# One contiguous run per partition for the inputs and weights of a decoder layer, with xT and w_dq loaded in one transfer each

## The chip, the cores and the metric

The kernel runs on 8 cores of one Trainium2 chip. Each core computes one batch element of the layer, with its own copy of all weights, and no core talks to another. A time is the device time of the slowest core, in microseconds (us). Before the change the median of 3 timed runs is 165.92 us (165.83 to 166.61).

## The reference

One decoder layer on `x` of shape (8, 512, 256), with three sub-blocks; after each, the block's output is added to its input and normalised over the 256 features.

```
q  = elu(x @ Wq + bq) + 1                      # linear attention, 16 heads of 16
kv = (x @ Wd + bd) @ Wu + bu                   # latent of 64
k  = elu(k) + 1;  context = k^T v;  out = (q context) / (q . sum k)
x  = layernorm(x + out @ Wo + bo)
x  = layernorm(x + softmax_attention(x, ctx) @ Wo2 + bo2)    # keys and values from ctx_1024
x  = layernorm(x + sum over the top 2 of 4 experts of w_e * relu(x Wi^T + lora_e(x)) @ Wo_ffn^T)
```

The change touches only how the inputs and weights lie in device memory, how they are loaded, and the first matmuls (x @ Wd and x @ Wq).

## The kernel before, in words

The kernel is written engine by engine: each of SyncE (SP), GpSimd (POOL), ScalarE (ACT), VectorE (DVE) and TensorE (PE) has its own list of instructions in a fixed order, and semaphores order the lists among each other. There is no planner. Features lie on the 128 partitions in C = 2 chunks, tokens in NT = 4 tiles of 128.

**Loading.** All loads are issued at the start by two queues. SP (lines 332 to 340) issues xT chunk 0, xT chunk 1, w_u, w_k2, rows, x, w_v2, w_o and w_q2, in this order. ACT (lines 499 to 502) issues w_dq chunk 0, w_dq chunk 1, cols and ctxT, and only then starts its own computing. Each load has a semaphore, and the two chunks of xT and of w_dq have one each. In device memory a weight is a plain (rows, columns) array with row c * 128 + p; partition p receives row p and row 128 + p, two separate runs. Later, SP issues w_o2, loraB and w_ga behind the transfers of the Q parts, and w_i and w_out behind a wait for these to land.

**The first matmuls.** PE first runs seven matmuls on a tile of zeros (`keep_warm(7, 7)`, line 991 is the helper). Then, for each chunk c, it waits for w_dq[c] and xT[c] and adds that chunk's half of x @ Wd into bank 0 (`project_half`, line 976). These are f32 matmuls, and each is two passes in the trace, so four passes of line 976 in all. Four passes of line 970 follow, for the first 128 columns of x @ Wq (`project`). Then, as soon as ACT has copied the latent out (line 530), eight passes with w_u give keys and values (line 1005). Call the start of the first of these the w_u start: everything after it is the same before and after the change.

**What follows.** The linear attention (to about 36 us), the splitting of Q and K into bf16 parts and their stacking by DMA, the softmax attention (to about 115 us), and the experts (to the end). The `keep_warm` helper stands at several places where PE would otherwise idle.

Of the kernel before, what the change touches and what calls it, by code (L numbers as in the profile page):

```python
# [13 lines left out]
P = 128  # L14
# [54 lines left out]
def decoder_layer(nc, d):  # L69
    T, D = d["x"].shape  # L70
    E, R = d["ffn_A"].shape[:2]
    F = d["ffn_WiT"].shape[1]
    RL = d["attn_Wu"].shape[0] - 1
    NT, C, FC = T // P, D // P, F // P
    ER = E * R
# [9 lines left out]

    x_v = d["x"].rearrange("(p j) n -> p j n", j=NT)
    out_v = d["out"].rearrange("(p j) n -> p j n", j=NT)
    xT_v = d["xT"].rearrange("(c p) t -> p c t", p=P)
    c_v = d["ctxT"].rearrange("(c p) t -> p c t", p=P)

    def chunk(m):
        return slice(m * P, (m + 1) * P)
# [5 lines left out]
    with ExitStack() as ctx:  # L98
        def sb(name, shape, dt=F32):
            return ctx.enter_context(nc.sbuf_tensor(name, shape, dt))  # L100

        def sem(name):
            return ctx.enter_context(nc.semaphore(name))
# [14 lines left out]
        w_o2 = sb("w_o2", [P, C, D])  # L118
        w_ga = sb("w_ga", [P, C, GC])
# [5 lines left out]
        bg_row = rows[:, 3 * D:].rearrange("p (j e) -> p j e", e=E)  # L125
        loraB = sb("loraB", [ER, F])
        loraB_part = [sb(f"loraB_part{i}", [ER, F], BF16) for i in range(NSPLIT)]
        lora_k = sb("lora_k", [P, F], BF16)

# [24 lines left out]
        with ExitStack() as early:  # L154
            def sb_early(name, shape, dt=F32):
                return early.enter_context(nc.sbuf_tensor(name, shape, dt))

            w_dq = sb_early("w_dq", [P, C, RL + D])
            w_d, w_q = w_dq[:, :, 0:RL], w_dq[:, :, RL:RL + D]
            w_u = sb_early("w_u", [RL + 1, 2 * D])  # L160
            w_o = sb_early("w_o", [P, C, D])
            w_q2 = sb_early("w_q2", [P, C, D])
            w_k2 = sb_early("w_k2", [P, C, D])
            w_v2 = sb_early("w_v2", [P, C, D])
            x = sb_early("x", [P, NT, D])
            xT = sb_early("xT", [P, C, T])
            x1T = xT
            ctxT = sb_early("ctxT", [P, C, T])
# [14 lines left out]

        w_i = sb("w_i", [P, C * F])
        w_out = sb("w_out", [P, FC * D])
        w_i_part = [sb(f"w_i_part{i}", [P, C * F], F32R) for i in range(2)]
        w_out_part = [sb(f"w_out_part{i}", [P, FC * D], F32R) for i in range(2)]
# [24 lines left out]
        fin = x1  # L212


        xT_in = [sem(f"xT_in{c}") for c in range(C)]
        w_dq_in = [sem(f"w_dq_in{c}") for c in range(C)]
        cols_in = sem("cols_in")
        rows_in = sem("rows_in")
        w_u_in = sem("w_u_in")
# [1 line left out]
        ctxT_in = sem("ctxT_in")  # L221
        w_k2_in = sem("w_k2_in")
        w_o_in = sem("w_o_in")
        w_v2_in = sem("w_v2_in")
        w_q2_in = sem("w_q2_in")
        KS_in = sem("KS_in")
        QS_in = [sem(f"QS_in{c}") for c in range(C)]
        w_o2_in = sem("w_o2_in")
        w_ga_in = sem("w_ga_in")
        loraB_in = sem("loraB_in")  # L230
        lora_in = sem("lora_in")
        w_i_in = sem("w_i_in")
        w_out_in = sem("w_out_in")
# [7 lines left out]
        lat_done, lat_ready = sem("lat_done"), sem("lat_ready")  # L241
# [82 lines left out]
        @block.sync  # L324
        def _(sp):
            def load(dst, src, signal):
                sp.dma_start(dst, src).then_inc(signal, 16)

            def by_chunk(name):
                return d[name].rearrange("(c p) n -> p c n", p=P)  # L330

            for c in range(C):
                load(xT[:, c, :], xT_v[:, c, :], xT_in[c])
            load(w_u[:, :], d["attn_Wu"], w_u_in)
            load(w_k2[:, :, :], by_chunk("xattn_WkT"), w_k2_in)
            load(rows[:, :], d["rows"].partition_broadcast(P), rows_in)
            load(x[:, :, :], x_v, x_in)
            load(w_v2[:, :, :], by_chunk("xattn_WvT"), w_v2_in)
            load(w_o[:, :, :], by_chunk("attn_Wo"), w_o_in)
            load(w_q2[:, :, :], by_chunk("xattn_WqT"), w_q2_in)  # L340


            def stack_K(part, signal):
                sp.wait_ge(signal, C)
                for t in range(NTERM):
                    if K_PART[t] == part:
                        sp.dma_start(KS[t * DH:(t + 1) * DH, :, :], k_part[part][:, :, :]).then_inc(KS_in, 16)

            def stack_Q(c, part, signal, count):
                sp.wait_ge(signal, count)  # L350
                for t in range(NTERM):
                    if Q_PART[t] == part:
                        sp.dma_start(QS[t * DH:(t + 1) * DH, c:H:C, :], q_part[part][:, c, :]).then_inc(QS_in[c], 16)  # L353

            stack_K(0, khi_ready)
            stack_K(1, kmid_ready)
            stack_K(2, klo_ready)
            stack_Q(0, 0, qhi_ready, 1)
            stack_Q(0, 1, qmid_ready, 1)
            stack_Q(0, 2, qlo_ready, 1)  # L360
            stack_Q(1, 0, qhi_ready, 2)
            stack_Q(1, 1, qmid_pool, 1)
            stack_Q(1, 2, qlo_pool, 1)

            load(w_o2[:, :, :], by_chunk("xattn_WoT"), w_o2_in)
            load(loraB[:, :], d["ffn_BT"], loraB_in)
            load(w_ga[:, :, :], by_chunk("ffn_WgA"), w_ga_in)

            sp.wait_ge(QS_in[1], 16 * NTERM)
            sp.wait_ge(mx_free, EARLY)  # L370
            load(w_i[:, :].rearrange("p (c n) -> p c n", c=C), by_chunk("ffn_WiT"), w_i_in)
            load(w_out[:, :].rearrange("p (c n) -> p c n", c=FC), by_chunk("ffn_WoT"), w_out_in)

            for h in range(2):
                sp.wait_ge(ln_even[2], h + 1)
                sp.wait_ge(ln_odd[2], h + 1)
                sp.dma_start(out_v[:, 2 * h:2 * h + 2, :], fin[:, 2 * h:2 * h + 2, :]).then_inc(out_st, 16)
            sp.wait_ge(out_st, 16 * 2)
# [114 lines left out]

        @block.scalar
        def _(act):
            def by_chunk(name):
                return d[name].rearrange("(c p) n -> p c n", p=P)

            for c in range(C):
                act.dma_start(w_dq[:, c, :], by_chunk("attn_Wdq")[:, c, :]).then_inc(w_dq_in[c], 16)  # L500
            act.dma_start(cols[:, :], d["cols"]).then_inc(cols_in, 16)
            act.dma_start(ctxT[:, :, :], c_v).then_inc(ctxT_in, 16)


            act.wait_ge(warm_ready, 1)
# [460 lines left out]
        def _(pe):  # L966
            def project(bank, w, src, cols, done, rows=P):

                for c in range(C):
                    last = nc.tensor.matmul(ps[0:rows, bank, :], w[:, c, cols], src[:, c, :], start=(c == 0),  # L970
                                            stop=(c == C - 1))
                last.then_inc(done, 1)

            def project_half(bank, w, src, cols, c, done, rows=P):

                ins = nc.tensor.matmul(ps[0:rows, bank, :], w[:, c, cols], src[:, c, :], start=(c == 0), stop=(c == C - 1))  # L976
                if c == C - 1:
                    ins.then_inc(done, 1)
# [9 lines left out]
            def keep_warm(bank, n):  # L988

                for _ in range(n):  # L990
                    nc.tensor.matmul(ps[:, bank, :], warm[:, 0:P], warm[:, :], start=True, stop=True)  # L991
# [1 line left out]

            pe.wait_ge(warm_ready, 1)
            keep_warm(7, 7)
            for c in range(C):
                pe.wait_ge(w_dq_in[c], 16)
                pe.wait_ge(xT_in[c], 16)
                project_half(0, w_d, xT, slice(0, RL), c, lat_done, RL)
            project(5, w_q, xT, chunk(0), q_done)  # L1000
            pe.wait_ge(w_u_in, 16)
            pe.wait_ge(lat_ready, 1)
# [374 lines left out]
```

## Time and profile before

| | |
|---|---|
| median of 3 timed runs | 165.92 us (165.83 to 166.61) |
| profiled execution, its slowest core (core 1), first to last instruction | 165.2 us |
| spans of the eight cores in it | 160.5 to 165.2 us |
| busy on core 1: PE, DVE, ACT, POOL | 143.6, 110.3, 72.1, 62.4 us |

The profile page is one execution, on its slowest core. The page has no other time for this execution than its span; the timed runs' median stands 0.7 us above it. Its section on 40 equal slices shows DMA busy in the first four slices (the loads), around slices 8 to 12 and 16 to 20 (the stacking and the expert weights), and at the end. The granted clock of PE stands there in tenths of its full speed.

### The profile page before, as it was taken

How to read it: one execution, taken by the hardware profiler on the slowest of the kernel's cores; microseconds unless marked ns; L12 is line 12 of the kernel's file. 1: busy time of each engine (PE TensorE's matmuls, PEld its weight loads, DVE VectorE, ACT ScalarE, POOL GpSimd, SP SyncE). 2: the span in 40 equal slices, each digit the busy share in tenths (PEclk: the TensorE clock that was granted, in tenths of full speed). 3: DMA queues.
4: the chain of work that ended last, by engine and by line, in shares of the span. 5: the costliest groups of instructions: out<-in, count | busy, mean ns of one | idle time of the engine just before them, and what ended most of it. 6: DMA issues, size and time to landing. Idle time of an engine off the chain costs nothing.

```text
span 165.2 us, 2363 instructions; the slowest of 8 cores (160.5 to 165.2 us)
## 1 busy us (share of the span) xinstructions
PE 143.6 (87%) x869; PEld 74.0 (45%) x869; DVE 110.3 (67%) x253; ACT 72.1 (44%) x100; POOL 62.4 (38%) x73
## 2 busy tenths in 40 slices
PE   6599899999907998997798999999997998999910
PEld 2134566863302433331323333333573995689910
DVE  2064757854826489979788979538457184999891
ACT  3017406533000269774466687976313503655011
POOL 6974300740170007039999300000004600499432
PEclk9999999999995699999779999999999999999997
DMA  5996000899980004979400000000000000000003
GB/s 120 197 309 218 0 0 4 124 121 116 117 95 0 0 0 88 123 138 326 146 18 6 0 0 4 0 0 0 4 2 0 4 0 0 0 0 4 0 0 127
DMA packets 7417, 9.96 MB, mean 60 GB/s; under 512 B 1085, under 2 KB 5181, under 8 KB 7406
## 3 DMA queue, kind: packets, MB, share of 16 engines
q1 hardware_dynamic: 6510, 8.76, 27.7%
q10 hardware_dynamic: 704, 0.86, 2.1%
q0 software_dynamic: 192, 0.20, 0.5%
q8 instruction: 7, 0.11, 0.3%
q14 instruction: 4, 0.03, 0.1%
HBM read 5.94 MB, written 0.52 MB: 39 GB/s over the span
## 4 chain that ended last, share of the span: by engine, by line
PE 63%; DVE 18%; DMA 8%; ACT 3%; SPq 2%; POOL 2%; issue 2%; POOLq 0%; ACTq 0%; DVEq 0%
PE ps L1124 10%; PE ps L1085 8%; PE ps L1112 7%; PE ps L1231 7%; PE ps L1253 6%; DVE nm L767 5%; DMA w_dq<-in_attn_Wdq 4%; DMA QS<-q_part 4%; PE ps L976 3%; PE ps L991 3%; PE ps L970 3%; PE ps L1095 3%; DVE stats L655 3%; SPq L353 2%; PE ps L1149 1%
## 5 line engine op out<-in xcount | busy, mean ns | idle before, releaser
L767 DVE TENSOR_REDUCE nm<-ps 128x1 f32<-128x512 f32 x64 | 42.9, 687 | 13.7 <-PE ps L1085 12.5
L591 ACT ACTIVATE prob<-ps 128x1024 f32<-128x1024 f32 x32 | 32.7, 1024 | 13.3 <-PE ps L1112 12.6
L1085 PE MATMUL ps<-KS,QS 96*128 96x512 bf16 x58 | 23.6, 417 | 6.8 <-DMA QS<-q_part 4.4
L1124 PE MATMUL ps<-prob,V 128*32 128x256 f32 x256 | 20.1, 402 | 0.3 <-DVE O L849 0.3
L1112 PE MATMUL ps<-QS,KS 99*128 99x512 bf16 x64 | 19.7, 389 | 0.0
L411 POOL TENSOR_TENSOR rstd<-vareps,half 128x2 f32<-128x2 f32 x6 | 4.5, 751 | 39.6 <-DVE vareps L661 39.6
L1085 PEld LDWEIGHTS ps<-KS,QS 96*128 96x128 bf16 x58 | 5.7, 100 | 24.8 <-DVE nm L767 14.7
L487 POOL TENSOR_TENSOR hid_part<-prob,hid_part 128x512 fp32r<-128x512 f32 x7 | 11.9, 1736 | 11.5 <-ACT hid_part L516 11.5
L516 ACT ACTIVATE QS<-ps 3x1024 bf16<-3x1024 bf16 x7 | 7.1, 1017 | 20.2 <-PE ps L1095 20.2
L991 PE MATMUL ps<-warm 128*128 128x512 bf16 x41 | 13.7, 460 | 1.3 <-DVE warm L648 1.3
L1253 PE MATMUL ps<-w_out_part,hid_part 128*128 128x256 f32 x96 | 12.5, 289 | 0.0
L1231 PE MATMUL ps<-x2T_part,w_i_part 128*128 128x256 f32 (+1 forms) x72 | 12.5, 327 | 0.0
L1253 PEld LDWEIGHTS ps<-w_out_part,hid_part 128*128 128x128 f32 x96 | 12.0, 189 | 0.3
L1124 PEld LDWEIGHTS ps<-prob,V 128*32 128x32 f32 x256 | 5.6, 109 | 12.3 <-issue 8.1
L1231 PEld LDWEIGHTS ps<-x2T_part,w_i_part 128*128 128x128 f32 x72 | 10.2, 190 | 1.2 <-issue 0.2
L944 DVE TENSOR_TENSOR prob<-prob,O 128x512 f32<-128x512 f32 x8 | 7.8, 974 | 0.3
L1112 PEld LDWEIGHTS ps<-QS,KS 99*128 99x128 bf16 x64 | 5.5, 99 | 5.0 <-issue 1.9
L512 ACT ACTIVATE x<-x,shift,rstd 128x256 f32<-128x256 f32 x4 | 2.4, 600 | 12.0 <-POOL shift L415 12.0
L991 PEld LDWEIGHTS ps<-warm 128*128 128x128 bf16 x41 | 4.4, 112 | 6.8 <-issue 3.5
L401 POOL MEMSET KS<- 3x8192 bf16 x1 | 6.9, 6919 | 0.1
L693 DVE TENSOR_SCALAR headbias<-headmask,cols 128x8 f32<-128x8 f32 x1 | 2.5, 2485 | 6.2 <-DMA cols<-in_cols 6.2
L1095 PE MATMUL ps<-identb,nm_part 128*3 128x128 bf16 x64 | 5.3, 230 | 1.5 <-DVE nm_part L789 1.3
(181 smaller groups left out, 227.3 us busy)
## 6 DMA issues: line engine op xcount, KB each, us to landing
KS<-k_part SPq DMA_DIRECT2D x6, 256.0 KB, 8.3
QS<-q_part SPq DMA_DIRECT2D x12, 128.0 KB, 5.4
w_i<-in_ffn_WiT SPq DMA_DIRECT2D x1, 1024.0 KB, 5.9
w_out<-in_ffn_WoT SPq DMA_DIRECT2D x1, 1024.0 KB, 8.9
xT<-in_xT SPq DMA_DIRECT2D x2, 256.0 KB, 5.3
ctxT<-in_ctxT ACTq DMA_DIRECT2D x1, 512.0 KB, 11.6
x<-in_x SPq DMA_DIRECT2D x1, 512.0 KB, 11.1
out<-x SPq DMA_DIRECT2D x2, 256.0 KB, 2.1
```

The costliest lines, as they stand in the source:

```text
L487: nc.gpsimd.tensor_tensor(hid_part[1][:, f % HID, :], hid[:, f, :], hid_part[0][:, f % HID, :].bitcast(F32), ALU.subtract).then_inc(hid_lo, 1)
L516: return nc.scalar.activation(dst, src, ACT.Copy)
L591: nc.scalar.activation(prob[:, u % PROBS, 2 * i:2 * i + 2, :], ps[:, SC[p % 2]:SC[p % 2] + 2, :], ACT.Exp, scale=SCALE).then_inc(exp_done, 1)
L767: nc.vector.reduce_max(nm[:, g % 2, t, j:j + 1], ps[:, MX[n % 2], :], AX_X, negate=True)\
L944: nc.vector.tensor_tensor(hid[:, f, :], hid[:, f, :], t2[:, f % 2, :], ALU.add).then_inc(h_ready, 1)
L991: nc.tensor.matmul(ps[:, bank, :], warm[:, 0:P], warm[:, :], start=True, stop=True)
L1085: nc.tensor.matmul(ps[:, MX[n % 2], :], QS[0:ROWS, slot(g, j), chunk(t)], KS[0:ROWS, slot(g, j), :], start=True, stop=True).then_inc(mx_do ...
L1095: last = nc.tensor.transpose(ps[ROWS:MROWS, MB, :].bitcast(BF16)[:, a * T + t * P:a * T + (t + 1) * P], nm_part[:, g % 2, t, :, 2 * i + a] ...
L1112: last = nc.tensor.matmul(ps[:, SC[p % 2] + a, :], KS[0:MROWS, head, chunk(kt)], QS[0:MROWS, head, :], start=True, stop=True)
L1124: last = nc.tensor.matmul(ps[32 * j:32 * j + 32, OB, queries], V[:, kt, GH * g + j, :], prob[:, u % PROBS, j, queries], start=(kt == 0 and ...
L1231: nc.tensor.matmul(ps[:, f % Z, ts], w_i_part[w][:, c * F + f * P:c * F + (f + 1) * P], x2T_part[a][:, c, ts], start=(n == 0 and c == 0 an ...
L1253: last = nc.tensor.matmul(ps[:, Z + j // 2, (j % 2) * D:(j % 2 + 1) * D], hid_part[a][:, f % HID, chunk(j)], w_out_part[w][:, f * D:(f + 1 ...
```

## The change

Nine weights, ctxT and xT are rearranged on the host before the launch, so that what partition p needs of them is one contiguous run: an array of rows c * 128 + p becomes an array [128, chunks, columns]. The loads then name these arrays whole. xT is loaded by one instruction instead of two, w_dq too, and each has one semaphore. PE waits for both, and then does both halves of x @ Wd in one go. The order of the issues, the tiles in the on-chip memory, and every other instruction stay as they are.

```diff
-        xT_in = [sem(f"xT_in{c}") for c in range(C)]
-        w_dq_in = [sem(f"w_dq_in{c}") for c in range(C)]
+        xT_in = sem("xT_in")
+        w_dq_in = sem("w_dq_in")
...
-            for c in range(C):
-                load(xT[:, c, :], xT_v[:, c, :], xT_in[c])
+            load(xT[:, :, :], d["xT"], xT_in)
             load(w_u[:, :], d["attn_Wu"], w_u_in)
-            load(w_k2[:, :, :], by_chunk("xattn_WkT"), w_k2_in)
+            load(w_k2[:, :, :], d["xattn_WkT"], w_k2_in)
...
-            load(w_i[:, :].rearrange("p (c n) -> p c n", c=C), by_chunk("ffn_WiT"), w_i_in)
-            load(w_out[:, :].rearrange("p (c n) -> p c n", c=FC), by_chunk("ffn_WoT"), w_out_in)
+            load(w_i[:, :].rearrange("p (c n) -> p c n", c=C), d["ffn_WiT"], w_i_in)
+            load(w_out[:, :].rearrange("p (c n) -> p c n", c=FC), d["ffn_WoT"], w_out_in)
...
-            for c in range(C):
-                act.dma_start(w_dq[:, c, :], by_chunk("attn_Wdq")[:, c, :]).then_inc(w_dq_in[c], 16)
+            act.dma_start(w_dq[:, :, :], d["attn_Wdq"]).then_inc(w_dq_in, 16)
             act.dma_start(cols[:, :], d["cols"]).then_inc(cols_in, 16)
-            act.dma_start(ctxT[:, :, :], c_v).then_inc(ctxT_in, 16)
+            act.dma_start(ctxT[:, :, :], d["ctxT"]).then_inc(ctxT_in, 16)
...
             keep_warm(7, 7)
-            for c in range(C):
-                pe.wait_ge(w_dq_in[c], 16)
-                pe.wait_ge(xT_in[c], 16)
-                project_half(0, w_d, xT, slice(0, RL), c, lat_done, RL)
+            pe.wait_ge(w_dq_in, 16)
+            pe.wait_ge(xT_in, 16)
+            project(0, w_d, xT, slice(0, RL), lat_done, RL)
             project(5, w_q, xT, chunk(0), q_done)
...
+    by_row = lambda w: w.reshape(-1, P, w.shape[1]).swapaxes(0, 1)
+    for n in ("attn_Wdq", "attn_Wo", "xattn_WqT", "xattn_WkT", "xattn_WvT", "xattn_WoT", "ffn_WgA", "ffn_WiT", "ffn_WoT"):
+        shared[n] = by_row(shared[n])
```

## Rows read from the trace of the kernel before

**Rows 1.** Spans of the cores, and mean granted clock of each.

```profile
core 0: 164.5 us, clock 0.940
core 1: 165.2 us, clock 0.962
...
core 4: 164.7 us, clock 0.934
...
core 6: 160.5 us, clock 0.966
```

**Rows 2.** Chain of waits, core 1, first 50 us: start us, us, what.

```profile
1.23 6.82 DMA w_dq<-in_attn_Wdq
```

**Rows 3.** Timeline of PE, core 1: start us, us, engine line, idle before.

```profile
1.25 3.17 PE L991 MATMUL ps<-warm 128*128 128x512 bf16 x7 [1.25 <-DVE warm L648]
...
5.09 1.97 PE L976 MATMUL ps<-xT,w_dq 128*64 128x512 f32 x2 [0.66 <-DMA w_dq<-in_attn_Wdq]
...
8.09 1.97 PE L976 MATMUL ps<-xT,w_dq 128*64 128x512 f32 x2 [1.03 <-DMA w_dq<-in_attn_Wdq]
...
13.09 3.17 PE L1005 MATMUL ps<-w_u,lat 65*128 65x512 f32 x7
```

**Rows 4.** The tile w_dq on core 1: passes, ns min/median/max of one.

```profile
L970 PE MATMUL ps<-xT,w_dq x8: 590/594/1223, 10.0 to 17.8; 128*128 128x512 f32 x8
```

**Rows 5.** Timeline of PE, core 0.

```profile
5.54 1.07 PE L976 MATMUL ps<-xT,w_dq 128*64 128x512 f32 x2 [1.12 <-DMA w_dq<-in_attn_Wdq]
7.81 1.60 PE L976 MATMUL ps<-xT,w_dq 128*64 128x512 f32 x2 [1.19 <-DMA w_dq<-in_attn_Wdq]
...
12.28 1.88 PE L1005 MATMUL ps<-w_u,lat 65*128 65x512 f32 x4
```

**Rows 6.** Two stretches of core 0: busy by engine, granted clock, DMA share, GB/s.

```profile
4.80:8.20 3.40, 1.46 (x3) 0.38 (x4) 0.00 (x0) 0.00 (x0) 3.40 (x1) 1.00 0.75 163
8.20:11.60 3.40, 3.40 (x5) 1.18 (x4) 2.28 (x1) 0.68 (x1) 3.12 (x1) 0.50 0.97 342
```

**Rows 7.** Timeline of PE, core 4.

```profile
4.73 1.88 PE L976 MATMUL ps<-xT,w_dq 128*64 128x512 f32 x2 [0.31 <-DMA w_dq<-in_attn_Wdq]
7.63 1.07 PE L976 MATMUL ps<-xT,w_dq 128*64 128x512 f32 x2 [1.02 <-DMA w_dq<-in_attn_Wdq]
...
10.45 3.60 PE L1005 MATMUL ps<-w_u,lat 65*128 65x512 f32 x8
```

**Rows 8.** Timeline of PE, core 6.

```profile
7.08 1.07 PE L976 MATMUL ps<-xT,w_dq 128*64 128x512 f32 x2 [0.52 <-DMA w_dq<-in_attn_Wdq]
...
9.91 3.60 PE L1005 MATMUL ps<-w_u,lat 65*128 65x512 f32 x8
```

**Rows 9.** Timeline of the two issuing queues, core 1, first 7 us.

```profile
0.80 0.89 ACTq L500 DMA_DIRECT2D w_dq<-in_attn_Wdq  x2
0.80 0.86 SPq L327 DMA_DIRECT2D xT<-in_xT  x2
...
2.20 0.45 ACTq L502 DMA_DIRECT2D ctxT<-in_ctxT  x1
...
3.71 0.78 SPq L327 DMA_DIRECT2D w_v<-in_xattn_WvT  x1
```

**Rows 10.** DMA issues, core 1: count, KB each, median us from issue to landing.

```profile
ctxT<-in_ctxT ACTq DMA_DIRECT2D x1, 512.0 KB, 11.6
...
w_v<-in_xattn_WvT SPq DMA_DIRECT2D x1, 256.0 KB, 11.3
```

**Rows 11.** Timeline of core 1, PE: first uses of ctxT with w_k2, and of w_o.

```profile
20.95 1.02 PE L976 MATMUL ps<-ctxT,w_k 128*128 128x512 f32 x2
...
27.59 3.69 PE L984 MATMUL ps<-w_o,attT 128*128 128x256 f32 x16
```

**Rows 12.** Timeline of SP, core 1: the issue of w_i.

```profile
71.48 0.37 SPq L327 DMA_DIRECT2D w_i<-in_ffn_WiT  x1
```

**Rows 13.** The tile w_i on core 1: its first reader.

```profile
L470 POOL CAST w_i_part<-w_i x4: 602/608/622, 82.6 to 88.4; 128x512 fp32r<-128x512 f32 x4
```

More of the change, by code:

```diff
@@ L71, in decoder_layer @@
     E, R = d["ffn_A"].shape[:2]
-    F = d["ffn_WiT"].shape[1]
+    F = d["ffn_WiT"].shape[2]
     RL = d["attn_Wu"].shape[0] - 1
@@ L87, in decoder_layer @@
     out_v = d["out"].rearrange("(p j) n -> p j n", j=NT)
-    xT_v = d["xT"].rearrange("(c p) t -> p c t", p=P)
-    c_v = d["ctxT"].rearrange("(c p) t -> p c t", p=P)
     def chunk(m):
@@ L327, in load @@
                 sp.dma_start(dst, src).then_inc(signal, 16)
-            def by_chunk(name):
-                return d[name].rearrange("(c p) n -> p c n", p=P)
-            for c in range(C):
-                load(xT[:, c, :], xT_v[:, c, :], xT_in[c])
+            load(xT[:, :, :], d["xT"], xT_in)
             load(w_u[:, :], d["attn_Wu"], w_u_in)
-            load(w_k2[:, :, :], by_chunk("xattn_WkT"), w_k2_in)
+            load(w_k2[:, :, :], d["xattn_WkT"], w_k2_in)
             load(rows[:, :], d["rows"].partition_broadcast(P), rows_in)
             load(x[:, :, :], x_v, x_in)
-            load(w_v2[:, :, :], by_chunk("xattn_WvT"), w_v2_in)
-            load(w_o[:, :, :], by_chunk("attn_Wo"), w_o_in)
-            load(w_q2[:, :, :], by_chunk("xattn_WqT"), w_q2_in)
+            load(w_v2[:, :, :], d["xattn_WvT"], w_v2_in)
+            load(w_o[:, :, :], d["attn_Wo"], w_o_in)
+            load(w_q2[:, :, :], d["xattn_WqT"], w_q2_in)
             def stack_K(part, signal):
@@ L363, in _ @@
             stack_Q(1, 2, qlo_pool, 1)
-            load(w_o2[:, :, :], by_chunk("xattn_WoT"), w_o2_in)
+            load(w_o2[:, :, :], d["xattn_WoT"], w_o2_in)
             load(loraB[:, :], d["ffn_BT"], loraB_in)
-            load(w_ga[:, :, :], by_chunk("ffn_WgA"), w_ga_in)
+            load(w_ga[:, :, :], d["ffn_WgA"], w_ga_in)
             sp.wait_ge(QS_in[1], 16 * NTERM)
             sp.wait_ge(mx_free, EARLY)
-            load(w_i[:, :].rearrange("p (c n) -> p c n", c=C), by_chunk("ffn_WiT"), w_i_in)
-            load(w_out[:, :].rearrange("p (c n) -> p c n", c=FC), by_chunk("ffn_WoT"), w_out_in)
+            load(w_i[:, :].rearrange("p (c n) -> p c n", c=C), d["ffn_WiT"], w_i_in)
+            load(w_out[:, :].rearrange("p (c n) -> p c n", c=FC), d["ffn_WoT"], w_out_in)
             for h in range(2):
@@ L495, in _ @@
         def _(act):
-            def by_chunk(name):
-                return d[name].rearrange("(c p) n -> p c n", p=P)
-            for c in range(C):
-                act.dma_start(w_dq[:, c, :], by_chunk("attn_Wdq")[:, c, :]).then_inc(w_dq_in[c], 16)
+            act.dma_start(w_dq[:, :, :], d["attn_Wdq"]).then_inc(w_dq_in, 16)
             act.dma_start(cols[:, :], d["cols"]).then_inc(cols_in, 16)
-            act.dma_start(ctxT[:, :, :], c_v).then_inc(ctxT_in, 16)
+            act.dma_start(ctxT[:, :, :], d["ctxT"]).then_inc(ctxT_in, 16)
             act.wait_ge(warm_ready, 1)
@@ L1363 @@
     }
-    own = [{"x": x, "xT": x.reshape(P, -1, D).transpose(2, 1, 0).reshape(D, -1), "ctxT": c.T}
+    by_row = lambda w: w.reshape(-1, P, w.shape[1]).swapaxes(0, 1)
+    for n in ("attn_Wdq", "attn_Wo", "xattn_WqT", "xattn_WkT", "xattn_WvT", "xattn_WoT", "ffn_WgA", "ffn_WiT", "ffn_WoT"):
+        shared[n] = by_row(shared[n])
+    own = [{"x": x, "xT": by_row(x.reshape(P, -1, D).transpose(2, 1, 0).reshape(D, -1)), "ctxT": by_row(c.T)}
            for x, c in zip(a["x"], a["ctx_1024"])]
```

## The prediction

> **What bounds the kernel now.** I read the table of cores first: the time is the slowest core's, core 1 with 165.2 us, and cores 4 and 0 are close behind with 164.7 and 164.5, while core 6 needs 160.5 [rows 1]. All cores have the same instructions and shapes, so what separates them is when data arrive and which clock PE is granted. Then the chain of waits: its first long piece is the load of w_dq, 6.82 us up to 8.05 [rows 2]. Nothing but the four passes of w_d, the four of w_q and the w_u passes follows on PE until 13 us, so the first 13 us are bound by the landing of xT and w_dq and then by PE. Last I read PE's own timeline in that stretch, core by core, since the change lies there.
>
> On core 1, PE runs seven matmuls on zeros until 4.42, waits 0.66 us, runs the two passes of chunk 0 from 5.09 (1.97 us), waits 1.03 us, and runs chunk 1 from 8.09; the w_u start is 13.09 [rows 3]. The reader is to see two more things. First, a pass of line 970 takes 590 ns once the stage is under way and 1,223 at its start, and the pairs of line 976 before it take 1.97 us [rows 3, 4]: core 1 does its first passes at about half speed. Second, the cores differ in this. From the start of chunk 1 to the w_u start there are six passes on every core: 5.00 us on core 1 (8.09 to 13.09) and 4.47 on core 0 (7.81 to 12.28), but 2.82 on core 4 (7.63 to 10.45) and 2.83 on core 6 (7.08 to 9.91) [rows 3, 5, 7, 8]. Core 0 shows the reason in its clock: 1.00 (2.4 GHz) up to 8.2, then 0.50 (1.2 GHz) up to 11.6, after PE had waited twice, 1.12 and 1.19 us, for w_dq [rows 5, 6]. Cores 1 and 0, slow here, had waited 0.66 and 1.12 us between the matmuls on zeros and chunk 0; core 4, fast here, only 0.31 [rows 3, 5, 7]. So chunk 0's passes do two things: two of eight passes are done before the last bytes are there, and PE is kept from a long gap.
>
> The Trainium skill, "TensorE: Matmul & The Clock Gate", section "HAM oscillation — how this bites in real kernels", says that a wait for a DMA between stretches of matmuls puts the array back to the low clock, so that the next stretch starts slow. Core 0's row agrees (0.50 after two waits of over 1.1 us). By that rule alone all eight passes would run at the low clock on every core, and the result would be the upper bound below, some 0.7 us above the value I take.
>
> **The change part by part.** Call L the time at which PE can begin with w_d; before, on core 1, that is 5.09 for chunk 0 and 8.09 for chunk 1.
>
> (a) Landing of the merged transfers. The same bytes go in the same order through the same two queues. What goes is one issue on each: half of 0.86 us for xT, half of 0.89 for w_dq [rows 9], so the second half is asked for about 0.45 us earlier. The trace does not show packets twice as long. From below: nothing is gained, or the single completion waits for a straggler, 0.5 us later at worst (half of the 1.0 us by which chunk 1 starts later on core 1 than on core 6 [rows 3, 8]). From above: all lands when chunk 0 did, 8.09 - 5.09 = 3.0 us earlier. I take 0.6, the 0.45 of the issue and a little for fewer packets, as the issue is the nearest row. Then L is 7.0 on core 4, 7.5 on core 1, 7.2 on core 0.
>
> (b) Chunk 0's passes move behind L. On core 1 that puts 1.97 us on the path at the low clock; on core 0, 1.07 [rows 3, 5].
>
> (c) Clock. PE now has nothing from 4.42 to L, 2.6 us or more on each core; no core waited that long before. Eight passes after L cost, from below, 1.07 + 2.83 = 3.9 us (core 6, full clock), and from above 1.97 + 5.00 = 6.97 (core 1, low clock) [rows 3, 8]. Since every core's wait is longer than those of cores 0 and 1, I take the mean of these two cores' eight passes, (1.07 + 4.47) = 5.54 and 6.97, that is 6.25 us.
>
> (d) Sum. The w_u start becomes L + 6.25, and what follows is added as it was. Core 1: 165.2 + (7.5 + 6.25 - 13.09) = 165.9. Core 0: 164.5 + (7.2 + 6.25 - 12.28) = 165.7. Core 4: 164.7 + (7.0 + 6.25 - 10.45) = 167.5. Cores that were fast at the start lose most, 2.8 us on core 4, and core 1 only 0.7. From the w_u start to the end core 4 needs 154.2 us, cores 0 and 1 152.2 and 152.1, core 6 150.6: that is the luck of each core with its clock later on (core 4 has the lowest mean, 0.934 [rows 1]), and it need not fall on the same core again. So the slowest lies between 165.9 (no such draw) and 167.5 (a draw like core 4's); I take the middle, 166.7. That is a span; the timed median stands 0.7 us above the profiled span, so 167.4.
>
> (e) The other loads. They are hidden, and faster ones change nothing. On core 1 ctxT lands at 2.20 + 11.6 = 13.8 and is first used, with w_k2, at 20.95; w_v2 lands at 3.71 + 11.3 = 15.0 and is used behind w_o, whose first use is 27.59 [rows 9 to 11]. The issue of w_i is at 71.48 and its first reader starts at 82.6, on POOL, behind POOL's own work [rows 12, 13]. The covers are 7 to 12 us. If a cover were gone, PE would wait for ctxT and each us of lateness would be one of time; nothing here makes a load later by 7 us. SP has fewer packets to hand out and is sooner at its first wait, which it reaches long before the K parts exist. No wait is added: PE has two waits instead of four, and behind them stand the same passes.
>
> **The rivals.** A, early landing (faster). L comes at about 5.1, when only chunk 0 landed before, since long packets move the second half at once. For it speaks that chunk 0 of both was there at 5.09 on core 1 and 4.73 on core 4 [rows 3, 7]; against it, that chunk 1 then took 2.9 to 3.0 us more for the same bytes. PE's gap is then 0.7 us, as on core 1 before; eight passes cost between 3.9 and 4.9, say 4.4. Core 4: 164.7 + (5.1 + 4.4 - 10.45) = 163.75; core 0 161.7. With 0.7, 164.4. It decides where L is below 5.5: there even core 4 is no later (5.5 + 4.9 = 10.4).
> The Trainium skill, "DMA: Bandwidth & Descriptors", section "Anatomy of one DMA — SWDGE (gpsimd) path", gives 2.0 us and the bytes at 436 GB/s for one transfer; for the 832 KB of xT and w_dq (128 x 2 x 512 and 128 x 2 x 320 numbers of 4 bytes) that makes an estimate of 3.95 us, a landing at 4.75 and rival A's result. It was fitted on another path than the one used here, and core 1's 6.82 us up to 8.05 [rows 2] differ from it by far.
>
> B, no change. L comes about 1.1 us earlier than chunk 1 did, and the clock rises on the way (five us for eight passes). Core 4: 164.7 + (6.5 + 5.0 - 10.45) = 165.75, core 1 164.1; with 0.7, 166.4. For it speaks that halves of a transfer differ by over a us among cores already (chunk 1 starts at 7.08 on core 6, 8.09 on core 1 [rows 3, 8]); against it, the long gap of PE.
>
> C, the packets stay as they were and the landing with them (L = 7.6 on core 4, 8.1 on core 1). Then 6.25 us follow: core 4 164.7 + (7.6 + 6.25 - 10.45) = 168.1, core 1 166.5; with 0.7, 168.8 if core 4's draw falls again. What speaks against it is only that one issue less must save its 0.45 us.
>
> **How the numbers follow.** The forecast, 167.4, has 0.50, A 0.17, B 0.25 and C 0.08. A measurement of this kernel tells a difference from none at about 0.5%, 0.83 us: below 165.1 is faster, above 166.75 slower. Forecast and C give slower 0.58, B same 0.25, A faster 0.17. For the range: low ends by A at 164.4 and by the bound of 3.0 us, high ends by the upper bounds of (a) and (c) at 164.7 + (8.1 + 6.97 - 10.45) + 0.7 = 170.0. Leaving out a tenth at either side gives 165.0 to 168.8. The forecast's own range is 166.5 to 168.5.
>
> **What would show it.** Right: in the trace after, PE idle from 4.4 to a first pass of line 976 at 6.3 to 7.5, then eight passes without a gap, at 1.0 to 1.1 us each on most cores for a part of them; w_u starts at 12 to 14 on all cores instead of 9.9 to 13.1; the chain beginning with w_dq or xT; later stages as before, moved by 1 to 3 us. Wrong: first passes below 5.5, or eight passes in 4 us on the slowest core, or a gain in a later stage, which would mean that a load there was not hidden.

## The result, and the profile after

After the change the median of 6 timed runs is 167.89 us (166.96 to 168.48), before it was 165.95 in the runs beside them; the ratio is 1.0105, with a 95% interval from 1.0075 to 1.0134. So the kernel became slower by about 1%: 1.7 us by the ratio, 1.9 by the medians. Some executions of every kernel, of the one before too, have a die or both at a lower granted clock and take some per cent longer; the ratios here and below leave them out, the medians do not.

The table of cores after the change (span, mean granted clock), to be held against [rows 1]:

```profile
...
core 5: 166.2 us, clock 0.959
core 6: 161.0 us, clock 0.958
core 7: 166.2 us, clock 0.959
```

Cores 5 and 7 are the slowest now, cores 6 and 2 (161.2) the fastest, with the same instructions; the other four take 163.7 to 165.6. The chain of waits of core 5, first 50 us (start, us, what), answers to [rows 2]:

```profile
0.80 7.42 DMA w_dq<-in_attn_Wdq
```

The load of w_dq is still its first long piece, and behind it stand eight passes of x @ Wd and x @ Wq instead of six: two have moved behind the landing. PE's timeline on core 5, to be read beside [rows 3] (`project` is line 960 now, the w_u matmuls are line 994, the matmuls on zeros line 981):

```profile
8.26 6.02 PE L960 MATMUL ps<-xT,w_dq 128*64 128x512 f32 x8 [3.84 <-DMA w_dq<-in_attn_Wdq]
14.12 3.60 PE L994 MATMUL ps<-w_u,lat 65*128 65x512 f32 x8
```

PE waits 3.84 us, and then the eight passes take 5.86 us (8.26 to 14.12). One core of the fast pair, core 6, in the same view:

```profile
1.25 3.09 PE L981 MATMUL ps<-warm 128*128 128x512 bf16 x7 [1.25 <-DVE warm L638]
6.08 3.85 PE L960 MATMUL ps<-xT,w_dq 128*64 128x512 f32 x8 [1.74 <-DMA w_dq<-in_attn_Wdq]
9.76 3.60 PE L994 MATMUL ps<-w_u,lat 65*128 65x512 f32 x8
```

Here the wait is 1.74 us and the passes take 3.68. Two things separate the cores: 2.18 us in the landing and 2.18 us in the passes. The second is the clock. On core 5 the passes behind the landing that start before 12.8 last 1,061 to 1,130 ns, and those of the same shape after it 590 to 594; on core 6 all are short (passes of line 960 on core 5, then on core 6, ns min/median/max of one):

```profile
L960 PE MATMUL ps<-xT,w_dq x12: 590/594/1130, 8.3 to 18.8; 128*128 128x512 f32 x8, 128*64 128x512 f32 x4
L960 PE MATMUL ps<-xT,w_dq x12: 590/592/697, 6.1 to 14.5; 128*128 128x512 f32 x8, 128*64 128x512 f32 x4
```

Core 5 had the low clock from the start. Its seven matmuls on zeros take 610 to 634 ns each, where later ones take 379, and on the other cores it is much the same; only on cores 2 and 6 is the seventh shorter already (558 and 554), so these two reached the full clock before they waited. A view of the granted clock reads 1.00 on core 5 all the while, because the trace's record of that core's clock begins only with the rise at 12.77; there the lengths of the passes tell the level.

Core 0 has the change of its clock in the rows, as in [rows 6] (stretch, length, busy by engine, granted clock, DMA share, GB/s):

```profile
4.80:8.20 3.40, 0.70 (x2) 0.33 (x3) 0.00 (x0) 0.00 (x0) 3.40 (x1) 1.00 0.80 217
8.20:11.60 3.40, 3.40 (x5) 0.89 (x4) 2.94 (x1) 0.68 (x1) 3.11 (x1) 0.50 1.03 286
```

It was granted the full clock (2.4 GHz) from 4.8 to 8.2, where PE waited for w_dq until 7.5 (3.08 us in all), and half of it (1.2 GHz) up to 11.6, while PE was busy throughout. So the long wait met the clock in two ways: cores 0 and 3 had the full clock and lost it at 8.2 and 8.5, cores 1, 4, 5 and 7 did not have it yet, and on cores 2 and 6 it held. From the w_u start to its end each core takes 151.2 to 152.3 us, 151.9 in the mean. Before, the mean was 151.9 too, though single cores lay between 149.7 and 154.2; nothing later moved in the mean.

### The profile page after: what moved, and what is told of

The parts are those of the page before. It is cut to its first block, busy times and chain, and to the rows that moved or that the text cites. A ratio compares the mean times of both kernels' runs of the same rounds, so it can differ in the third digit from the quotient of the medians.

```text
span 166.2 us, 2360 instructions; the slowest of 8 cores (161.0 to 166.2 us)
## 1 busy us (share of the span) xinstructions
PE 142.2 (86%) x869; PEld 74.0 (44%) x869; DVE 110.2 (66%) x253; ACT 72.1 (43%) x100; POOL 62.2 (37%) x73
## 4 chain that ended last, share of the span: by engine, by line
PE 62%; DVE 20%; DMA 8%; ACT 3%; SPq 2%; issue 2%; POOL 2%; POOLq 0%; DVEq 0%
PE ps L1113 9%; PE ps L1074 8%; PE ps L1101 8%; PE ps L1220 7%; PE ps L1242 6%; DVE nm L757 5%; PE ps L960 5%; DMA w_dq<-in_attn_Wdq 4%; DMA QS<-q_part 4%; PE ps L981 3%; PE ps L1084 3%; DVE stats L645 3%; SPq L347 2%; PE ps L966 2%; DVE nm_part L770 2%
## 5 line engine op out<-in xcount | busy, mean ns | idle before, releaser
L757 DVE TENSOR_REDUCE nm<-ps 128x1 f32<-128x512 f32 x64 | 42.9, 686 | 13.9 <-PE ps L1074 12.8
L960 PE MATMUL ps<-xT,w_dq 128*128 128x512 f32 (+1 forms) x12 | 7.9, 798 | 3.8 <-DMA w_dq<-in_attn_Wdq 3.8
## 6 DMA issues: line engine op xcount, KB each, us to landing
x<-in_x SPq DMA_DIRECT2D x1, 512.0 KB, 11.3
```

The source lines that it names most:

```text
L757: nc.vector.reduce_max(nm[:, g % 2, t, j:j + 1], ps[:, MX[n % 2], :], AX_X, negate=True)\
```

## The experiments

Each ratio is against the kernel before, run on the same chip beside it.

**Only the wait is moved.** The kernel before, with its layout and its four transfers.

```diff
             for c in range(C):
                 pe.wait_ge(w_dq_in[c], 16)
                 pe.wait_ge(xT_in[c], 16)
-                project_half(0, w_d, xT, slice(0, RL), c, lat_done, RL)
+            project(0, w_d, xT, slice(0, RL), lat_done, RL)
```

> The kernel before with its layout and its four transfers; only PE waits for all four before its first pass. Theory: as slow as after the change or a little slower, 168.0 (167.3 to 168.7), since chunk 1 landed at 6.7 to 8.0 there; the first passes of several cores at the low clock. Rival (layout and packets are the cause): 166.0, as before.

Measured: 168.49 us, ratio 1.0166 (1.0114 to 1.0219). PE's timeline on its slowest core, core 1:

```profile
7.75 6.77 PE L970 MATMUL ps<-xT,w_dq 128*64 128x512 f32 x8 [3.33 <-DMA w_dq<-in_attn_Wdq]
14.36 1.02 PE L1005 MATMUL ps<-w_u,lat 65*128 65x512 f32 x2
```

The whole loss is there without any change of layout or transfer: a wait of 3.33 us, then 6.61 us for eight passes. Chunk 0 of w_dq had landed 4.0 us after its issue on this core, that of xT 3.8, and both lay unused.

**The joining without the layout.** xT and w_dq in one transfer each, with one semaphore and one wait each as in the change, and two runs per partition as before.

```diff
-            for c in range(C):
-                load(xT[:, c, :], xT_v[:, c, :], xT_in[c])
+            load(xT[:, :, :], xT_v, xT_in)
...
-                act.dma_start(w_dq[:, c, :], by_chunk("attn_Wdq")[:, c, :]).then_inc(w_dq_in[c], 16)
+            act.dma_start(w_dq[:, :, :], by_chunk("attn_Wdq")).then_inc(w_dq_in, 16)
```

> The layout in memory of the kernel before (two runs per partition), but xT and w_dq in one transfer each and one wait for both. Theory: the joining costs, not the layout: 167.9 (167.2 to 168.6). Rival (the contiguous layout with its longer packets costs): 166.0 to 166.5. If long packets help the landing, this one is 0.3 us slower than after the change.

Measured: 168.61 us, ratio 1.0145 (1.0052 to 1.0239), at the upper end of what the theory said. The interval holds the ratio after the change, so a gain of the layout on top of the joining is possible but not shown.

**More matmuls on zeros after the change.** The change as it is, with PE busy longer.

```diff
-            keep_warm(7, 7)
+            keep_warm(7, 15)
```

> The kernel after the change with 15 instead of 7 matmuls on zeros ahead of the first wait, so that PE is busy to about 6 to 7.5 us. Theory with the clock: the eight passes run at 590 ns on most cores, 3.7 to 4.2 us instead of 5.3 to 5.9 on the slow cores, and the time falls by 1.2 to 2 us to about 166.2. Rival (only the two passes behind the landing cost, and the clock would have been low anyway): no gain, 167.9 to 168.3. Rival (landing): 167.9.

Measured: 166.05 us, ratio 1.0004 (0.9961 to 1.0046). PE's timeline on core 5, whose landing was the latest of the eight:

```profile
1.25 4.98 PE L981 MATMUL ps<-warm 128*128 128x512 bf16 x15 [1.25 <-DVE warm L638]
...
8.16 3.85 PE L960 MATMUL ps<-xT,w_dq 128*64 128x512 f32 x8 [1.93 <-DMA w_dq<-in_attn_Wdq]
11.85 3.17 PE L994 MATMUL ps<-w_u,lat 65*128 65x512 f32 x7
```

The landing is as late as on core 5 of the changed kernel (8.16 against 8.26), but the passes take 3.69 us instead of 5.86, and on all eight cores it is 3.68 to 3.69. On core 5 the zeros have come down to 379 or 380 ns from the ninth on, so the full clock was there before the wait of 1.93 us, and it stayed. Eight matmuls that compute nothing give the whole loss back. That does not make the clock the whole price: before the change cores 0, 1 and 2 ran passes at the low clock too [rows 3, 5], and that is given back with the rest. In the mean over the cores the passes behind the last landing took 3.44 us before (six) and 5.14 after (eight). At the full clock they are 2.83 and 3.68. So of the 1.70 us more, 0.85 are the two passes that moved and 0.85 the lower clock; this is one execution of each kernel.

**Two transfers again, the layout kept.**

```diff
-            load(xT[:, :, :], d["xT"], xT_in)
+            for c in range(C):
+                load(xT[:, c, :], d["xT"][:, c, :], xT_in[c])
```

and the same for w_dq and for PE's waits. This arrangement was run twice.

> The contiguous layout of all weights and inputs is kept, but xT and w_dq are loaded in two transfers each again, and PE waits for each chunk alone. Theory (the gap of PE and the two passes moved behind the last landing cost the time): the time goes back to that of the kernel before, 165.9 (165.4 to 166.4); chunk 0's passes start at 4.3 to 5.6 again. Rival (longer packets or the layout delay the landing, the waits are innocent): about 167.5 or more, as after the change.

> Contiguous layout with two transfers each for xT and w_dq, a second time, since chunk 0 landed at up to 8.0 us on single cores in both profiles of this arrangement. If reading every second run of the new layout delays chunk 0: it lands later than 6 us on at least two cores again, and the time is 0.2 to 0.7% above the kernel before. If that was the disturbance of those runs: chunk 0 lands at 4.2 to 5.5 on all cores and the time is that of the kernel before within 0.3%.

Measured: 166.25 us, 1.0052 (1.0008 to 1.0095), and then 167.2 us, 1.0096 (1.0056 to 1.0135). The first lies in the theory's range of 165.4 to 166.4, the second well above it, and both ratios lie clear of 1: undoing the joining alone does not bring the whole time back. The second run gave more than the 0.2 to 0.7% forecast for a late chunk 0. Its profile shows why on core 2:

```profile
5.91 1.97 PE L968 MATMUL ps<-xT,w_dq 128*64 128x512 f32 x2 [1.49 <-DMA w_dq<-in_attn_Wdq]
8.65 1.97 PE L968 MATMUL ps<-xT,w_dq 128*64 128x512 f32 x2 [0.77 <-DMA w_dq<-in_attn_Wdq]
```

Chunk 0 comes at 5.91 here, and after 6.0 on cores 1, 4 and 6; on the eight cores before it was used from 4.35 to 5.54. PE is again idle for 1.49 us, and its passes are slow.

**Which tensors' layout does that.** Two kernels with 9 matmuls on zeros ahead of chunk 0 and 3 between the chunks. In one, xT and w_dq are as before and all others contiguous; in the other, xT and w_dq are contiguous and loaded by halves, and all others as before. The edit of the second, without the zeros and the arranging on the host:

```diff
-    xT_v = d["xT"].rearrange("(c p) t -> p c t", p=P)
+    xT_v = d["xT"]
...
-                act.dma_start(w_dq[:, c, :], by_chunk("attn_Wdq")[:, c, :]).then_inc(w_dq_in[c], 16)
+                act.dma_start(w_dq[:, c, :], d["attn_Wdq"][:, c, :]).then_inc(w_dq_in[c], 16)
```

> xT and w_dq in the layout and the two transfers each of the kernel before, the other nine tensors contiguous, and zeros 9 and 3. If reading every second run of xT and w_dq is what delayed chunk 0 in the split arrangement: chunk 0 lands at 4.2 to 5.3 and the time is that of the run with zeros 9 and 3 and the old layout, 0.994 of before within 0.3%. If the longer packets of the other loads delay it: chunk 0 at up to 6 us, 1.000 to 1.005 of before. If contiguous weights help anywhere: under 0.990.

> xT and w_dq in the contiguous layout but in two transfers each, so that each reads every second run of a row; all other tensors in the old layout; zeros 9 and 3. If reading every second run delays chunk 0: it lands at 5 to 6.3 us on several cores, the time 0.998 to 1.006 of before. If the other loads' packets were the cause: 4.2 to 5.3 and 0.994.

Measured: the rest contiguous 164.68 us, 0.9972 (0.9941 to 1.0003), just above the 0.994 within 0.3% that was forecast; xT and w_dq contiguous in halves 167.45 us, 1.0159 (1.0092 to 1.0226), worse than expected. From issue to landing, w_dq's first and second half (the view of the tile gives least, median and largest) on core 7 of the second, and on core 7 of the kernel of the next experiment, which has the old layout everywhere:

```profile
DMA to landing us min/median/max: 6.6/7.1/7.7
```

```profile
DMA to landing us min/median/max: 4.0/4.9/5.8
```

Over the eight cores the first half takes 3.6 to 6.6 us in the one and 3.4 to 4.4 in the other; with the rest contiguous 3.4 to 4.3. So it is the reading of every second run of xT and w_dq that is late, and not the longer packets of the other loads. It is late on cores 1, 3, 5 and 7 alone, 5.4 to 6.6 us against 3.6 to 3.9 on cores 0, 2, 4 and 6, that is on one of each two neighbours. Which of the two tensors does it was not separated, and why it is late, the runs do not tell. The contiguous layout of the other tensors brings nothing that can be measured.

**The kernel before, with matmuls on zeros in its two gaps.**

```diff
-            keep_warm(7, 7)
+            keep_warm(7, 9)
             for c in range(C):
+                if c:
+                    keep_warm(7, 3)
                 pe.wait_ge(w_dq_in[c], 16)
```

First with 10 and 4 (on both layouts), then with 9 and 3.

> Contiguous layout, two transfers each for xT and w_dq, 10 instead of 7 matmuls on zeros ahead of chunk 0 and 4 more between the chunks. Theory (gap and clock): all first passes at 590 to 650 ns on nearly all cores, six passes after chunk 1 in 2.8 us, the slowest core's w_u start at about 11 instead of 12.8 to 14.5; 165.0 (164.4 to 165.6), 1 us below the kernel before. Rival (the clock of these passes is not what sets the slowest core): 166.0 to 166.3, as without the zeros.

> The kernel before, layout and transfers untouched, with the same zeros: 10 ahead of chunk 0 and 4 between the chunks. Theory: 165.0 (164.4 to 165.6), the same as with the contiguous layout within 0.5 us, since the layout alone does nothing. Rival (the contiguous layout helps or harms by itself): more than 0.7 us away from the run with the contiguous layout.

> The kernel before with 9 matmuls on zeros ahead of chunk 0 and 3 between the chunks (the run before had 10 and 4, and held chunk 1 back by up to 1.0 us on core 4). Theory: the slowest core's chunk 1 starts right at its landing and the clock still rises early; 164.9 (164.3 to 165.5), that is 0.5 to 1% below the kernel before. Rival (what is left is the luck of the clock in later stages, which no edit at the start changes): within 0.3% of the kernel before.

Measured: 10 and 4 on the old layout 165.27 us, 0.9978 (0.9941 to 1.0015). On the contiguous layout the executions spread from 164.84 to 179.07 us and no ratio was formed, so the 165.0 forecast for it stays untested; its one profile again has the first half of w_dq late on four cores, at 5.5 to 7.2 us from the issue. With 9 and 3: 164.44 us, ratio 0.994 (0.9911 to 0.9969), faster than both kernels. PE's timeline on its slowest core, core 5:

```profile
1.25 4.02 PE L991 MATMUL ps<-warm 128*128 128x512 bf16 x9 [1.25 <-DVE warm L648]
5.20 1.97 PE L976 MATMUL ps<-xT,w_dq 128*64 128x512 f32 x2
7.11 0.82 PE L991 MATMUL ps<-warm 128*128 128x512 bf16 x3
7.86 1.07 PE L976 MATMUL ps<-xT,w_dq 128*64 128x512 f32 x2
...
10.68 3.60 PE L1007 MATMUL ps<-w_u,lat 65*128 65x512 f32 x8
```

PE has no gap from 1.25 on, and the six passes behind chunk 1 take 2.82 us on this core. The w_u start is 9.3 to 10.8 on all eight cores, where it was 9.6 to 13.1.

**The later loads held back.** The kernel after the change; ctxT moves from ACT's queue to SP's, and SP waits for xT before it issues ctxT, w_k2 and the rest. Once with 10 matmuls on zeros, once with 7.

```diff
             load(w_u[:, :], d["attn_Wu"], w_u_in)
+            sp.wait_ge(xT_in, 16)
+            load(ctxT[:, :, :], d["ctxT"], ctxT_in)
...
-            act.dma_start(ctxT[:, :, :], d["ctxT"]).then_inc(ctxT_in, 16)
```

> The kernel after the change; ctxT moved from the ACT queue to SP, and SP issues ctxT, w_k2 and all later loads only when xT has landed; 10 zeros instead of 7. If the later loads' traffic delays xT and w_dq: both land at 5.0 to 5.8 on all cores instead of 6.0 to 8.2, the w_u start is at 9 to 10 on all, and the time about 163.5 to 164.5. If the pause in the transfers around 5 us has another cause: landings stay at 6 to 8 and the time at 166 to 167.

> As the run with held loads, but with 7 zeros as after the change. If the landing comes at 5.0 to 5.8, this is the early landing of the first rival: PE's gap is only about 1 us, 164.4 to 165.5, up to 1 us above the run with 10 zeros. If the landing stays: 167.9, as after the change.

Measured: 166.29 us, 0.9992 (0.9939 to 1.0045), and 167.54 us, 1.0087 (1.0044 to 1.013). The first passes start at 6.07 to 7.16 with 10 zeros and at 6.00 to 7.50 with 7, against 6.08 to 8.26 after the change. So the later loads may account for 0.8 to 1.1 us of the latest landings (one profile each). The two transfers do not land at 5.0 to 5.8 on all cores without them either; the landings and both times fit the other case that was forecast, another cause. Three stretches of core 3 in the run with 10 zeros (last column GB/s):

```profile
4.00:5.00 1.00, 1.00 (x3) 0.30 (x2) 0.00 (x0) 0.00 (x0) 0.94 (x2) 1.00 0.91 348
5.00:6.00 1.00, 0.47 (x2) 0.00 (x0) 0.00 (x0) 0.00 (x0) 1.00 (x1) 1.00 0.26 67
6.00:7.00 1.00, 0.84 (x2) 0.33 (x3) 0.47 (x1) 0.00 (x0) 1.00 (x1) 1.00 0.20 29
```

The core moves 348 GB/s in the fifth us and 67 and 29 in the sixth and seventh, with nothing else queued; PE's first pass there is at 6.16. Between the two runs, three matmuls on zeros again make 1.0%, where the first passes start at nearly the same times (6.75 and 6.69 us in the mean): with ten, six cores take 3.68 to 3.72 us for the eight passes and two 5.15 and 5.33, with seven all eight take 5.12 to 6.54.

## Why the prediction came out

The median, 167.89, lies within the range, and the sign is the one forecast. Step by step:

- **What bounds the kernel, and the way to it: right.** The change acts between 4.4 us and the w_u start alone. The late-wait run gives the loss with nothing but the step that the prediction named.
- **(a) Landing, 0.6 us earlier on every core: mis-sized.** The first pass starts at 7.11 us in the mean over the cores, where chunk 1 started at 7.38 before, so 0.3 earlier; on the latest core it is 8.26 against 8.09, later. Cores 0, 3, 5 and 7 lie at 7.5 to 8.3, the other four at 6.1 to 6.3, one of each two neighbours in either group. The same 0.6 would have put core 5 at 6.7; it came at 8.26. The second issue is gone, as predicted: w_dq is asked for in one issue of 0.40 us instead of 0.89 for two [rows 9]. The half that was asked for about 0.45 us earlier did not land earlier on every core.
- **(b) Two passes behind the landing: right** in place. At the full clock they are 0.85 us, 3.68 for eight less 2.83 for six.
- **(c) Eight passes in 6.25 us, on every core: near for the slowest cores, 0.4 us too long even there, and the "every" fell.** Measured 5.33 to 5.89 on six cores, and 3.68 on cores 2 and 6, which kept the full clock through waits of 1.7 and 1.8 us. That a wait longer than those of cores 0 and 1 before [rows 3, 5] always means the low clock was too simple. The prediction took the reason from core 0, where the clock fell after the waits. On core 1 before the change it had not risen yet: its first six passes took 1,061 to 1,223 ns, and 593 came only from 12.66. After the change four of the six slow cores were of core 1's kind: PE stopped before the clock had risen. With eight more zeros it rose first, and then held through a wait of 1.93 us. The rule of the Trainium skill that was weighed there ("TensorE: Matmul & The Clock Gate", section "HAM oscillation — how this bites in real kernels"), taken as the upper bound of 6.97 us, was too high on each core.
- **(d) The sum: the number came out in part by luck, from terms that were off against each other.** The slowest span is 166.2, forecast 166.7. The forecast was the middle between two cases, one of them with a draw like core 4's of 154.2 us after the w_u start; no core had such a draw after the change (151.2 to 152.3). The slow cores came from late landings instead. And 0.7 us between span and time was too little: the profiled execution after the change took 167.95 us, 1.7 above its slowest span, and the run with 15 zeros 165.16 against a span of 163.4. Each of the six runs after lies 1.7 to 1.8 above its slowest span. By that the profiled execution before took an estimated 166.9, more than any of its six timed runs (165.83 to 166.61): the 0.7 set a slow execution's span against the median of faster ones. Had 1.7 us been taken, the same sum would have given 168.4.
- **(e) The other loads are hidden: right.** On core 5 after the change ctxT lands at 1.72 + 9.6 = 11.3 us, earlier than on core 1 before [rows 9, 10], and its first use is at 21.52; with all the rest contiguous no gain can be measured.
- **The rivals.** A, early landing, did not come, nor with the later loads held back. The estimate from the Trainium skill, "DMA: Bandwidth & Descriptors", section "Anatomy of one DMA — SWDGE (gpsimd) path", a landing at 4.75 us, differs from the measured first passes at 6.08 to 8.26. B expected the clock to rise on the way, and it did on the six slow cores (core 5: from 12.8), but late: 5.33 to 5.89 us for eight passes, not 5.0, and the landing was not 1.1 us earlier. C, nothing gained in the landing, is closest to what the latest core did, but the joined transfer with the old layout, 1.0145, shows no clear step to the change's 1.0105.

What the prediction did not see is that the old layout has a merit of its own: chunk 0 of xT and of w_dq is a region by itself, and that of w_dq lands 3.2 to 4.7 us after its issue in the five profiles that have this layout in two transfers each.

## What to carry to other kernels

Joining two loads saves an issue of 0.4 us, and it takes away the point at which the consumer could begin: look at what the first half let start, and at the clock in which PE then works. Where PE must wait for a load in the first us of a kernel, fill the wait with matmuls on zeros, and measure the count: 15 instead of 7 was worth the whole 1% here, and 9 and 3 instead of 7 and 0 made the kernel before 0.6% faster. A layout with one run per partition brought nothing measurable here for loads that take the whole run, and it cost time where a load took half of each run.

## What was not expected of the hardware

- Reading one half of each contiguous row (2,048 of 4,096 bytes for xT, 1,280 of 2,560 for w_dq) landed up to 2.2 us later than reading the same bytes as a region by themselves: for w_dq 3.6 to 6.6 us from issue to landing against 3.4 to 4.4. The cause stays open.
- In one execution of one program, after the same seven matmuls, cores 2 and 6 had reached the full clock and kept it through waits of 1.7 and 1.8 us, while cores 1 and 4, with waits of 1.9 us, had not: they began their passes at 6.30 and 6.29 and took 5.72 and 5.63 us for eight. With 15 zeros the clock rose, by the zeros' lengths, between 3.9 and 7.0 us on the eight cores.
- xT and w_dq alone, with little else queued, still take until 6.0 to 7.5 us, with rates of up to 348 GB/s before. What holds them was not found. One pattern stands in all nine profiles with joined transfers or with halves of the contiguous layout: the four cores on which w_dq (its first half) takes longest to land are one of each pair 0 and 1, 2 and 3, 4 and 5, 6 and 7, and which one changes. After the change it took 6.7, 7.3, 7.4 and 7.3 us on cores 0, 3, 5 and 7, against 5.2 to 5.5 on their neighbours. That points to something that two neighbouring cores share; no run tests it.
